# Graph attention with residual norm: all of x in flight at once, maxima by TensorE, products a quarter earlier, a longer row-block tail

**Profiler page.** How to read it: one execution, slowest core, us unless ns; L and a number is a source line. 1 busy time by engine, 2 the same in 40 slices (tenths; PEclk the granted TensorE clock), 3 DMA queues, 4 the chain that set the end, 5 groups by cost and what they waited for, 6 DMA issues and landing times.

```text
span 1034.6 us, 24022 instructions
## 1 busy us (share of the span) xinstructions
PE 975.3 (94%) x9096; PEld 855.2 (83%) x9096; DVE 932.6 (90%) x2383; ACT 890.7 (86%) x1044; POOL 203.4 (20%) x209
## 2 busy tenths in 40 slices
PE   7798878999999999999999999999999999999995
PEld 7687778988887888788888888888888888878884
DVE  3799978799998989899898989999898989899895
ACT  4798989889898998889898998989898988889851
POOL 0054112031121203121121203121121203112121
PEclk9999998999999999999999999999999999999998
DMA  8686699999999999999999999999999999999910
GB/s 265 250 293 203 212 308 367 295 298 350 294 281 321 303 320 333 274 301 350 312 314 307 323 311 312 327 315 329 287 341 295 334 308 322 304 293 340 310 33 18
DMA packets 226341, 301.34 MB, mean 291 GB/s; under 512 B 70256, under 2 KB 95024, under 8 KB 226096
## 3 DMA queue, kind: packets, MB, share of 16 engines
q10 hardware_dynamic: 153872, 272.47, 85.1%
q1 hardware_dynamic: 72352, 27.31, 11.9%
HBM read 280.82 MB, written 4.23 MB: 276 GB/s over the span
## 4 chain that ended last, share of the span: by engine, by line
PE 42%; DMA 18%; ACT 14%; DVE 13%; issue 7%; ACTq 4%; POOL 1%; SPq 0%; DVEq 0%; POOLq 0%
PE acc L1104 20%; PE psT L1107 18%; DMA slabs<-in_adj_dram 17%; ACT x_sign L530 6%; ACT mask L489 6%; ACTq L316 4%; DVE x_sign L761 4%; PE acc L1110 3%; DVE shared L774 2%; DMA x_sign<-in_x_dram 1%; DVE shared L782 1%; DVE shared L752 1%; DVE values L712 1%; PE acc L1046 1%; PE psT L1036 1%
## 5 line engine op out<-in xcount | busy, mean ns | idle before, releaser
L1104 PE MATMUL acc<-values,shared 128*128 128x258 f16 x3840 | 863.5, 273 | 18.3 <-DVE scratch L796 15.6
L1107 PE MATMUL psT<-values,shared 128*128 128x258 f16 x3584 | 800.8, 274 | 0.0
L489 ACT ACTIVATE mask<-slabs 128x2048 uint8<-128x2048 int32 x256 | 487.6, 1906 | 73.5 <-DVE shared L755 44.3
L1104 PEld LDWEIGHTS acc<-values,shared 128*128 128x128 fp8e4 x3840 | 378.0, 98 | 72.0 <-issue 21.3
L1107 PEld LDWEIGHTS psT<-values,shared 128*128 128x128 fp8e4 x3584 | 344.0, 96 | 53.4
L530 ACT ACTIVATE x_sign<-s_row,steep_t 128x512 uint8<-128x512 f32 x512 | 338.5, 710 | 8.3 <-DVE shared L774 6.6
L761 DVE TENSOR_SCALAR x_sign<-s_row,neg_t 128x512 uint8<-128x512 f32 x512 | 256.9, 543 | 0.0
L782 DVE SCALAR_TENSOR_TENSOR shared<-shared 128x256 int32<-128x256 int32 x448 | 205.4, 499 | 0.0
L774 DVE SCALAR_TENSOR_TENSOR shared<-shared,x_sign 128x256 int32<-128x256 int32 x448 | 181.1, 445 | 4.1 <-PE acc L1110 1.8
L416 POOL TENSOR_TENSOR scratch<-mean_wh,empty 128x512 f32<-128x512 f32 x15 | 18.5, 1230 | 410.5 <-DVE rden L812 410.5
L755 DVE SCALAR_TENSOR_TENSOR shared<-mask,shared 128x256 int32<-128x256 int32 x118 | 70.4, 597 | 4.0
(11 more groups left out here) (116 smaller groups left out, 540.5 us busy)
## 6 DMA issues: line engine op xcount, KB each, us to landing
slabs<-in_adj_dram ACTq DMA_DIRECT2D x504, 512.0 KB, 8.9
x_sign<-in_x_dram SPq DMA_DIRECT2D x16, 256.0 KB, 4.9
slabs<-in_adj_dram SPq DMA_DIRECT2D x8, 512.0 KB, 6.1
scratch<-in_x_dram ACTq DMA_DIRECT2D x16, 256.0 KB, 8.7
s_row<-s_line SPq DMA_DIRECT2D x1, 3840.0 KB, 12.8
out_dram<-scratch ACTq DMA_DIRECT2D x15, 256.0 KB, 11.9
shared<-shared SPq DMA_TRANSPOSE x112, 8.5
out_dram<-scratch SPq DMA_DIRECT2D x4, 64.0 KB, 1.6
```

The costliest lines, as they stand in the source:

```text
L489: nc.scalar.activation(mask[n % MB], slab[n % RING], ACT.Sign).then_inc(mask_ready, 1)
L1104: ins = mm(acc[r][:, 0:2 * C1], pos[:, at:at + P], values_of[:, 0:2, :], start=start, stop=stop and apart, skip_group_check=True)
L1107: return mm(neg_acc[r][:, 0:2 * C1], neg[:, at:at + P], values_of[:, 2:4, :], start=start, stop=stop, skip_group_check=True)
```

**Starting point.**

| What | Before |
|---|---|
| Median time | 1032.48 us |
| Profiled execution, its time / span | 1036.56 us / 1034.6 us |
| TensorE, VectorE, ScalarE, GpSimd busy | 975.3, 932.6, 890.7, 203.4 us |
| TensorE busy, 60 to 80 us | 18.23 of 20 us |
| TensorE busy, 80 to 100 us | 16.88 of 20 us |
| VectorE / ScalarE busy, 80 to 100 us | 19.93 / 15.69 of 20 us |
| TensorE busy, 200 to 1000 us | 784.35 of 800 us |

**Computes.**

```python
def reference(x, adj, W, a):            # x (8192,128) f32, adj (8192,8192) int32
    Wh = x @ W                          # (8192,128)
    a1, a2 = a[:128, 0], a[128:, 0]
    e = (Wh @ a1)[:, None] + (Wh @ a2)[None, :]
    e = where(e > 0, e, 0.2 * e)        # leaky relu
    e = where(adj > 0, e, -9e15)
    h = elu(softmax(e, axis=1) @ Wh)
    return layernorm(x + h, axis=-1)
```

**Change tried.** All 16 loads of x are issued without waits, into the memory that later holds the values, with the first slab after ten of them and slabs two to four behind the rest. The following 20 slab loads move from ScalarE's queue to SyncE's. The maxima over partitions are taken by two TensorE transposes with a VectorE reduction between, instead of a GpSimd reduction. GpSimd makes the products from quarter one on (before: from quarter two), the first ahead of its branch, and waits for low parts instead of a split. The values of quarter zero move ahead of the branch. In the first group VectorE compares and packs ahead of the low parts and the split. The last four slabs (before: two) go by row block. TensorE sums four chunks of Wh ahead of the maxima. On ScalarE the sums of the group before are read out ahead of a compare, not behind it.

```diff
-        WIDE_Q = range(2, VQ - 2)
+        WIDE_Q = range(1, VQ - 2)
...
             for g in range(NG):
-                if g >= XR:
-                    sp.wait_ge(xt_ready, g - XR + 1)
-                sp.dma_start(x_nat[g % XR], x_rows[:, g * RB:(g + 1) * RB, :]).then_inc(x_landed[g % XR], 16)
-                if g % XR == XR - 1:
-                    load_slab(sp, g // XR)
+                if g == X_FIRST:
+                    load_slab(sp, 0)
+                sp.dma_start(x_nat[g], x_rows[:, g * RB:(g + 1) * RB, :]).then_inc(x_landed[g], 16)
+            for n in range(1, RING):
+                load_slab(sp, n)
...
+                for n in range(SP_LOADS):
+                    sp.wait_ge(mask_ready, n + 1)
+                    load_slab(sp, n + RING)
...
-            pool.wait_ge(pmax_in, 3)
-            nc.gpsimd.partition_all_reduce(stat[:, 3:6], stat[:, 0:3], P, RMAX).then_inc(pmax_out, 1)
...
+            pool.wait_ge(qs_ready, 4)
+            products_of(WIDE_Q[0])
             with pool.If(path_of(pool) == 1):
-                pool.wait_ge(qs_ready, 4)
-                for m in WIDE_Q:
-                    if m - 2 > 0:
-                        pool.wait_ge(pos_ready, 2 * (m - 2) + 1)
+                for m in WIDE_Q[1:]:
+                    pool.wait_ge(low_parts, m - 1)
                     products_of(m)
...
-                if n + RING < NG * SLABS:
+                if SP_LOADS <= n < NG * SLABS - RING:
                     act.wait_ge(mask_ready, n + 1)
                     load_slab(act, n + RING)
...
+            act.wait_ge(xt_ready, NG)
+            high_values(0)
...
-                    compare(g, m, g * SLABS + m)
                     if m == 3 and not first:
                         evacuate(g - 1)
                         load_res(g - 1)
+                    compare(g, m, g * SLABS + m)
...
-                    if first:
-                        low_values(m)
-                    split(g, n)
+                    if not first:
+                        split(g, n)
                     if m + 1 < SLABS:
                         compare(g, (m + 1) * SC, m + 1)
...
                         pack(i)
+                    if first:
+                        if m:
+                            low_values(m)
+                        split(g, n)
                     rest(g, n)
...
-                pe.wait_ge(neg_ready, NG * SLABS)
                 for r in range(RB):
-                    for m in range(SLABS - AHEAD, SLABS):
+                    for m in range(SLABS - TAIL, SLABS):
+                        if r == 0:
+                            pe.wait_ge(neg_ready, g * SLABS + m + 1)
...
-            sum_values(range(EARLY_SUMS))
+            sum_values(range(SUMS_AHEAD))
+            pe.wait_ge(pmax_in, 3)
+            nc.tensor.transpose(p_stat, stat[:, 0:3], ident[:, :]).then_inc(tops_turned, 1)
+            pe.wait_ge(tops_found, 1)
+            nc.tensor.transpose(p_tops, tops[:, 0:1].broadcast_to([3, P]), ident[0:3, 0:3]).then_inc(pmax_out, 1)
+            sum_values(range(SUMS_AHEAD, EARLY_SUMS))
```

More of the change, by code:

```diff
@@ L13 @@
 AX = mybir.AxisListType
-RMAX = bass.bass_isa.ReduceOp.max
 P = 128
@@ L48, in gat_kernel @@
     AHEAD = 2
+    TAIL = PB
     PACK_LEAD = 5
@@ L55, in gat_kernel @@
     CW = D + 2
-    XR = 4
+    X_FIRST = 10
+    SP_LOADS = 20
     VQ = NC // SC
@@ L119, in gat_kernel @@
         s_line = nc.dram_tensor("s_line", (NC, P), F32)
-        x_sign = sb("x_sign", [P, XR * GROUP], F32)
-        assert IB * SLAB <= 4 * XR * GROUP
-        x_nat = [x_sign[:, k * GROUP:(k + 1) * GROUP].rearrange("p (r d) -> p r d", r=RB) for k in range(XR)]
+        assert N <= NC * 2 * C1
+        x_nat = [v_words[:, k * GROUP:(k + 1) * GROUP].rearrange("p (r d) -> p r d", r=RB) for k in range(NG)]
+        x_sign = sb("x_sign", [P, IB * W4], F32)
         above = [x_sign[:, :].bitcast(U8)[:, k * SLAB:(k + 1) * SLAB] for k in range(IB)]
@@ L135, in gat_kernel @@
         gmax = sb("gmax", [P, NG], F32)
+        tops = sb("tops", [3, 1], F32)
         ident_h = sb("ident_h", [P, P], F16)
@@ L226, in gat_kernel @@
         p_lines = acc[0][0:NC, 0:P]
+        p_stat = acc[1][0:3, 0:P]
+        p_tops = acc[2][:, 0:3]
         p_mean = psT[3][:, 0:D]
@@ L231, in gat_kernel @@
         w_in_landed = sem("w_in_landed")
-        x_landed = [sem(f"x_landed{k}") for k in range(XR)]
+        x_landed = [sem(f"x_landed{k}") for k in range(NG)]
         slab_landed = [sem(f"slab_landed{k}") for k in range(RING)]
@@ L254, in gat_kernel @@
         pmax_in = sem("pmax_in")
+        tops_turned = sem("tops_turned")
+        tops_found = sem("tops_found")
         pmax_out = sem("pmax_out")
@@ L535, in _ @@
             act.wait_ge(srow_copied, 1)
-            act.wait_ge(xt_ready, NG)
             act.wait_ge(steep_ready, 1)
@@ L574, in group @@
                 for m in range(SLABS):
-                    if first:
+                    if first and m:
                         high_values(m)
-                        if m == 0:
-                            factors()
+                    elif first:
+                        factors()
                     if m == 9 and not first:
@@ L626, in _ @@
             with act.If(path_of(act) == 1):
-                load_next(0)
                 group(0, True)
@@ L675, in largest_wh @@
                                         apply_absolute_value=True).then_inc(gmax_ready, 1)
-            keep_wh(0)
-            for g in range(1, NG):
+            for g in range(NG):
                 keep_wh(g)
-                largest_wh(g - 1)
-            largest_wh(NG - 1)
+                largest_wh(g)
             nc.vector.tensor_reduce(stat[:, 0:1], wh[:, :, D], AX.X, ALU.max).then_inc(pmax_in, 1)
@@ L687, in _ @@
             link(nc.vector.tensor_scalar(neg_t[:, :], wh[:, :, D], -1.0, None, ALU.mult))
+            dve.wait_ge(tops_turned, 1)
+            nc.vector.tensor_reduce(tops[:, :], p_stat, AX.X, ALU.max).then_inc(tops_found, 1)
             dve.wait_ge(pmax_out, 1)
+            link(nc.vector.tensor_copy(stat[:, 3:6], p_tops))
             nc.vector.tensor_scalar(stat[:, T_NEG], stat[:, T_MAX], -1.0, None, ALU.mult).then_inc(bias_ready, 1)
@@ L1002, in _ @@
             compare(0, 0, 0)
+            low_values(0)
             path = path_of(dve)
@@ L1012, in _ @@
                 dve.wait_ge(srow_landed, 16)
+                dve.wait_ge(low_parts, 1)
+                dve.wait_ge(prod_ready, 2)
                 take_mean()
@@ L1030, in turn_x @@
             def turn_x(g):
-                pe.wait_ge(x_landed[g % XR], 16 * (g // XR + 1))
+                pe.wait_ge(x_landed[g], 16)
                 if g >= 2:
@@ L1035, in turn_x @@
                 for r in range(RB):
-                    ins = nc.tensor.transpose(p_xt[g % 2][:, r * P:(r + 1) * P], x_nat[g % XR][:, r, :], ident[:, :])
+                    ins = nc.tensor.transpose(p_xt[g % 2][:, r * P:(r + 1) * P], x_nat[g][:, r, :], ident[:, :])
                 ins.then_inc(xt_ready, 1)
@@ L1080, in _ @@
             EARLY_SUMS = NC // 2
+            SUMS_AHEAD = 4
             def sum_values(chunks):
@@ L1187, in _ @@
             with pe.If(path == 1):
-                for p in range(NG * SLABS - AHEAD):
+                for p in range(NG * SLABS - TAIL):
                     step(p)
```

**Predicted.** TensorE, busy 784 of 800 us, was taken to bound the bulk, VectorE the first group. Gains of 6 + 5 + 2.5 + 2.4, about 16 us, taken as 15.5, gave 1017 us, range 1008 to 1026.

**Effect.** Change in run time: -3.1%.

The kernel after takes 1001.5 us (median of four, 998.85 to 1002.86), against 1031.78 us before: ratio 0.9688, 95% interval 0.9656 to 0.9719. That is 30.3 us, twice the forecast and outside its range. The profiled executions lie a little further apart (spans 1034.6 and 1000.1 us).

The account below looks back on a forecast made before the run.

Parts of the forecast that it names:

- TensorE is busy 784 of the 800 us between 200 and 1000 us, so the bulk should only shift: Steady stretch: no gain of its own expected; only how early it begins and how long the end lasts should count.
- Setup and the first quarters: Start of the kernel: first products some 6 us earlier, and about 2.5 us more from GpSimd making quarter one.
- x in flight and an earlier quarter zero: Setup: stalls on x go, about 4.7 us; ScalarE's quarter-zero values come about 1.5 us sooner; first products some 6 us earlier.
- quarter one made by GpSimd: First group: GpSimd making this quarter's product saves about 2.5 us, as that slab took nearly 8 us.
- The waits for x: Setup, x groups seven to fifteen: stalls worth about 4.7 us of 15.3 us should go with x in flight.
- Taking the maxima by TensorE: Setup: maxima over partitions trade one hop for two, worth about nothing.
- First group: GpSimd's product partly leaves VectorE's compare and ScalarE loses load issues: about 4.9 us a slab for 5.35, 5 us altogether.
- ScalarE, which was also full when its load issues are counted: First group: issuing loads was counted as occupying ScalarE, about 1.2 us a slab, which moving the loads would remove.
- Tail: Kernel end: with four slabs by block, only the last block's epilogue follows TensorE's end near 1023; worth 2.4 us.
- The way to slower: First group: 20 slab loads queue behind the 3.8 MB broadcast on SyncE's queue and starve it, some 20 us, giving 1037 us.

**Why the prediction was right in its direction and wrong in its size.**

**The main cause of the measured gain is the smallest line of the change: ScalarE reads out the finished group ahead of a compare instead of behind it.** Alone in the kernel before it brought the time from 1031.0 to 1017.2 us; put back in the kernel after it cost 14.6 us, 1016.1 for 1001.5. That is about 14 of the 30.3 us gained. The prediction had no term for it.

**The step that failed: "TensorE is busy 784 of the 800 us between 200 and 1000 us, so the bulk should only shift".** The share was right, and the conclusion was not; the forecast put the steady stretch at nothing. The 16 us of idle time were no scatter: between 200 and 928 us TensorE stood 15.6 us, every time at a border of two groups, waiting for VectorE's combining step, which waited for ScalarE's read-out, which stood behind two compares. At the costliest border TensorE stood 2.25 us. After the change it stands 2.65 us in the same stretch, and VectorE's waits for the read-out (200 to 960 us) fall from 42.2 to 23.8 us. The diff named the order of read-out and compare, and the list of waits of the kernel before named the 15.6 us; the two were not put together. The slower clock behind two long stops adds 3.4 us (below), and 13.0 + 3.4 = 16.4 us is what the steady stretch gained (16.6 us between the third and the fifteenth group). The move of the read-out accounts for 12 to 13 of these by itself: over that stretch the executions with the read-out behind the compare take 701.7 and 706.2 us, the five with it ahead 687.4 to 692.8 us; the rest is within their spread.

**Setup and the first quarters: forecast 6 us for x in flight and an earlier quarter zero, and 2.5 us for quarter one made by GpSimd; measured 6 to 7 together.** With the first group's order put back to the old one in the kernel after, the first group's read-out starts at 126.6 us for 133.9 before, 7.3 us earlier, and what differs between these two is the setup, GpSimd's product of quarter one, the queue of the loads and the read-out itself. The read-out moved alone brings that start to 132.7 us, and 6.1 us remain. The waits for x disappeared: from the transposes of x group seven to those of group fifteen went 15.33 us before and 10.65 us after, 4.7 us as forecast; but group seven's now start 0.7 us later, so group fifteen's come only 4.0 us earlier. Taking the maxima by TensorE was indeed near nothing: from the last maximum of the partitions to the first factor went 36.09 to 36.88 us before and 31.80 to 33.17 us after, 0.6 us more. TensorE's first product starts 5.1 us earlier (44.33 for 49.42), a little under the 6 forecast. Quarter one took 7.75 us before and 5.58 us with GpSimd's product in the old order, 2.2 us less for the 2.5 forecast. The parts of the setup had no run of their own; these are readings of the traces.

**First group, where GpSimd's product was to move off VectorE's compare: forecast 5 us, measured 6.8 at its end, and 9 us of the whole time.** The mechanism was right and the size low. GpSimd's product and VectorE's compare collide (2.34 us for a compare pair that takes 0.87 alone); placed over the split and the rest, which read the turned mask from PSUM and keep 0.74 us, it stretches the compare to only 1.56 us. The low parts of quarters one to thirteen start from 46.8 to 101.4 us, 4.55 us a slab, against 5.24 us with the old order put back (45.6 to 108.5 us; in the kernel before 5.23); the forecast said 4.9 for 5.35. The Trainium skill, in "SBUF — State Buffer", section "Who interferes with whom", states that a VectorE instruction with at most one SBUF input outside the two-port modes does not contend with GpSimd, and that a `tensor_scalar` can enter such a mode. The trace agrees for split and rest (0.74 us beside GpSimd); for the compare, a `tensor_scalar`, it shows the delay (2.34 us for 0.87), but not which mode it ran in.

**The part of that term that was wrong: "ScalarE, which was also full when its load issues are counted."** With all loads put back on ScalarE's queue the kernel took 1002.2 us, with the same ratio to before (0.9687 for 0.9688). An issue of 0.55 to 0.64 us ran beside the engine's activations, not in their place: ScalarE was busy 50.69 of 54 us between 47 and 101 us there, with two such issues a slab on top. Adding them to the busy time, and the remark ahead of the prediction that an engine which issues a load is occupied, counted a cost that does not exist here. The Trainium skill, in "DMA: Bandwidth & Descriptors", section "Issuing engines are not separate DMA queues", says that issuing from several engines saves only the sequencer's time for it, usually small beside the transfer; this run shows no saving at all.

**Tail, where only the last block's epilogue was to follow TensorE's end: forecast 2.4 us, measured about 2.** With two slabs by row block in place of four, the stretch from the fifteenth group's read-out to the end is 2.1 us longer (68.4 for 66.3 us), and the stretch behind TensorE's last matmul is 11.4 us with two and 9.1 to 9.4 us with four. The time of that run, 1003.2 us, agrees, but is too close to 1001.5 to show it alone.

**The way to slower** (20 slab loads starving behind the broadcast of s on SyncE's queue) did not come: with these loads on the one queue or the other the time is the same.

The parts by themselves, about 6 + 6.8 + about 14 + 2, make about 29 us for the 30.3 measured. Some of them are read from single executions and some from medians, so that they agree within 1 to 2 us is as much as can be said.

**What to carry to other kernels.**

Where the limiting engine is 98% busy, ask what the other 2% are and whether they recur: a stop at every border of a loop is a chain through other engines, and the order of two instructions on an engine off the limit may be worth as much as all the work at the entry (about 14 us each here). Walk a diff line by line against the list of waits, also for the line that only swaps two calls. Before counting the issue of a transfer as occupation, look in the timeline whether the engine's own instructions pause for it.

**What was not expected of the hardware.**

Behind long stops TensorE's clock was lower for a while. In the kernel before, around the stop of 2.25 us, the rows in windows of 4 us (busy, clock, DMA share, GB/s) and a matmul of the slow part (0.42 us, 0.27 us at full clock):

```profile
436.00:440.00 4.00, 1.75 (x16) 0.99 0.73 202
440.00:444.00 4.00, 4.00 (x24) 0.59 1.05 384
444.00:448.00 4.00, 4.00 (x39) 1.00 1.09 363
...
442.22 0.42 PE L1107 MATMUL psT<-values,shared 128*128 128x258 f16 x1
```

The mean of 0.59 says that most of these 4 us were granted the lower level of 1.2 GHz; 24 matmuls were done where 2.4 GHz gave about 38. TensorE counts as fully busy there, so the loss is in no idle time. Over 200 to 928 us the windows below full clock (length times what is missing to 1.00, summed) make 3.4 us before (two borders) and, with the read-out put back in the kernel after, 3.4 us too (two borders); after, and with the read-out moved alone, none. The stops ahead of these four stretches were 2.2 to 2.9 us long, the longest of their runs.
